# The raw groups of a graph feed-forward kernel, spread over every fourth round; GpSimd's loop holds four rounds

### What does this kernel compute?

```python
x = x + relu((segment_sum(layernorm(x)[src], dst) + layernorm(x)) @ weight1)
t = layernorm(x)
# two experts per node by the router, weights by a softmax
y = t + sum over e of combine[:, e] * (gelu(t @ w1[e] + b1[e]) @ w2[e] + b2[e])
x = x + y
```

### What was edited?

The 12 raw groups become the eighth groups of rounds 0, 4, ... 44. GpSimd gathers seven slots in those rounds and eight in the others; its two loops over rounds become one loop of 12 passes whose body has four rounds, with the last slot of the last round behind it. TensorE computes raw_at from the round's number instead of stepping it. TensorE and the sync engine wait for the eighth slot's rows by a count computed in a register once a round (last_slot_rows).

```diff
@@ -52,10 +52,11 @@
 LN_TILES = 7
 LN_BATCHES = TILES // LN_TILES
 LN_BUFFERS, T_BUFFERS = 4, 2
-RAW_GROUPS, RAW_TILES = 12, 6
+RAW_GROUPS, RAW_TILES, RAW_EVERY = 12, 6, 4
 RAW_BATCHES = RAW_GROUPS * CHUNKS // RAW_TILES
 assert RAW_BATCHES * RAW_TILES == RAW_GROUPS * CHUNKS and RAW_BATCHES == SLOTS
 ROW_SLOTS = SLOTS - 1
+assert ITERS == RAW_GROUPS * RAW_EVERY + 1 and RAW_EVERY == 4
 PREFETCH = 5
 MAXES = 2 * D
 assert MAXES >= GROUPS + SLOTS
@@ -229,6 +230,11 @@
 
             return count, load, left
 
+        def last_slot_rows(engine, into, it):
+
+            engine.reg_mov(into, ((it * (RAW_EVERY - 1) + (RAW_EVERY - 1)) >> 2) + RAW_GROUPS)
+            engine.reg_alu(into, into, it + 1, ALU.max)
+
         def wait_table(engine):
 
             for k in range(T_BUFFERS):
@@ -266,7 +272,8 @@
                              xb[i * LN_BUFFERS + k]).then_inc(x_in[k], 16)
 
             sp.dma_start(raw_idx[:, :].rearrange("p (g c) -> p g c", c=CHUNKS),
-                         src.rearrange("(g u) p c -> u p g c", u=SLOTS)[SLOTS - 1, :, 0:RAW_GROUPS, :]
+                         src[0:RAW_GROUPS * RAW_EVERY * SLOTS].rearrange(
+                             "(g u) p c -> u p g c", u=RAW_EVERY * SLOTS)[SLOTS - 1]
                          ).then_inc(raw_idx_in, 16)
             over_batches(sp, load_x)
             for u in range(SLOTS):
@@ -279,7 +286,8 @@
                             (b1_sb[:, :], b1), (b2_raw[0:8, :], b2), (b2_raw[32:40, :], b2), (b2_raw[64:72, :], b2)):
                 sp.dma_start(buf, ap).then_inc(consts, 16)
             wait_table(sp)
-            tile, unit, summed, limit = (sp.alloc_register(f"sp_{r}") for r in ("tile", "unit", "summed", "limit"))
+            tile, unit, summed, limit, last_rows = (sp.alloc_register(f"sp_{r}") for r in (
+                "tile", "unit", "summed", "limit", "last_rows"))
             count, load_ends, ends_left = end_counts(sp, "sp")
 
             def lone_wait(sem, value):
@@ -335,6 +343,7 @@
             sp.reg_mov(summed, 0)
             with sp.Fori(0, ITERS) as it:
                 load_ends(it)
+                last_slot_rows(sp, last_rows, it)
                 sp.reg_mov(limit, pairs_ready())
                 with sp.If(sp.snap(unit) < sp.snap(limit)):
                     next_unit()
@@ -342,7 +351,8 @@
 
                     if u == SLOTS - 1:
                         lone_wait(idx_in[u], (it + 1) * 16)
-                    sp.wait_ge(row_in[u], (it + 1) * (16 * CHUNKS))
+                    landed = it + 1 if u < SLOTS - 1 else sp.snap(last_rows, min_val=RAW_GROUPS, max_val=ITERS)
+                    sp.wait_ge(row_in[u], landed * (16 * CHUNKS))
                     sp.dma_start(idx[:, u * CHUNKS:(u + 1) * CHUNKS],
                                  src[(it + 1) * SLOTS + u]).then_inc(idx_in[u], 16)
                     store_sums(u)
@@ -392,16 +402,19 @@
                         into, None, table,
                         bass.IndirectOffsetOnAxis(ap=idx[:, c:c + 1], axis=0)).then_inc(row_in[u], 16)
 
+            def gather_round(it, slots):
+                for u in range(slots):
+                    pool.wait_ge(slot_free[u], it)
+                    gather(it, u)
+
             for u in range(ROW_SLOTS):
                 gather(0, u)
-            with pool.Fori(1, RAW_GROUPS) as it:
-                for u in range(ROW_SLOTS):
-                    pool.wait_ge(slot_free[u], it)
-                    gather(it, u)
-            with pool.Fori(RAW_GROUPS, ITERS) as it:
-                for u in range(SLOTS):
-                    pool.wait_ge(slot_free[u], it)
-                    gather(it, u)
+            with pool.Fori(0, RAW_GROUPS) as q:
+                for r in range(1, RAW_EVERY):
+                    gather_round(q * RAW_EVERY + r, SLOTS)
+                gather_round(q * RAW_EVERY + RAW_EVERY, ROW_SLOTS)
+            pool.wait_ge(slot_free[SLOTS - 1], ITERS - 1)
+            gather(ITERS - 1, SLOTS - 1)
 
 
         @block.vector
@@ -825,8 +838,8 @@
 
 
 
-            step1, tile1, at, bank, unit, limit, raw_at = (pe.alloc_register(f"pe_{r}") for r in (
-                "step1", "tile1", "at", "bank", "unit", "limit", "raw_at"))
+            step1, tile1, at, bank, unit, limit, raw_at, last_rows = (pe.alloc_register(f"pe_{r}") for r in (
+                "step1", "tile1", "at", "bank", "unit", "limit", "raw_at", "last_rows"))
             count, load_ends, ends_left = end_counts(pe, "pe")
             AT = RING * CHUNKS * P
 
@@ -851,7 +864,10 @@
                 pe.reg_alu(at, at, AT - 1, ALU.bitwise_and)
 
             def walk(it, u, first_round=False):
-                pe.wait_ge(row_in[u], (it + 1) * (16 * CHUNKS))
+                if u < SLOTS - 1:
+                    pe.wait_ge(row_in[u], (it + 1) * (16 * CHUNKS))
+                elif not first_round:
+                    pe.wait_ge(row_in[u], pe.snap(last_rows, min_val=RAW_GROUPS, max_val=ITERS) * (16 * CHUNKS))
                 sum_group(u, False, None if first_round and u == 0 else (u - 1) % SLOTS)
                 with pe.While(lambda: ends_left(u) > 0):
                     pe.reg_alu(bank, bank, 512, ALU.bitwise_xor)
@@ -860,9 +876,6 @@
                     sum_group(u, True)
                     pe.reg_add(tile1, tile1, 1)
                     pe.reg_sub(count[u], count[u], 1)
-                if u == SLOTS - 1:
-                    pe.reg_add(raw_at, raw_at, raw_cols)
-                    pe.reg_alu(raw_at, raw_at, RAW_GROUPS * raw_cols, ALU.min)
 
             def hidden(m, e):
 
@@ -978,6 +991,9 @@
             pe.wait_ge(w_lo, 8)
             with pe.Fori(1, ITERS) as it:
 
+                pe.reg_mov(raw_at, (it >> 2) * raw_cols + (it & (RAW_EVERY - 1)) * (RAW_GROUPS * raw_cols))
+                pe.reg_alu(raw_at, raw_at, RAW_GROUPS * raw_cols, ALU.min)
+                last_slot_rows(pe, last_rows, it)
                 pe.reg_mov(limit, (pe.snap(tile1, min_val=1, max_val=TILES + 1) - 1) >> 1)
                 with pe.If(pe.snap(unit) < pe.snap(limit)):
                     m = unit_value()
```

### What did one profiled run look like?

The page is one execution under the profiler, slowest core; times in us unless marked ns, Lnnn a source line. Parts: engine busy times, 40 slices in busy tenths (PEclk is TensorE's granted clock), DMA queues, the critical chain, the costliest instruction groups (busy, mean ns, idle before and its releaser), DMA issues.

```text
span 2127.7 us, 54589 instructions
## 1 busy us (share of the span) xinstructions
PE 1867.0 (88%) x13356; PEld 1573.5 (74%) x13357; DVE 1592.8 (75%) x4413; ACT 762.3 (36%) x1576; POOL 1507.4 (71%) x1577
## 2 busy tenths in 40 slices
PE   0035999999999999999999999999999899899899
PEld 0003888888888888888788777777778777778778
DVE  8887888878777787877777677766767666666666
ACT  5754333333333333333333333333333233233234
POOL 7367767767677777777777777777777777777750
PEclk9986999999999999999999999999999999999999
DMA  7854444444445455444444444444444444444430
GB/s 284 310 159 149 142 134 134 141 135 143 129 139 152 137 145 144 145 137 138 141 136 137 140 134 134 140 135 135 137 135 132 138 132 132 135 132 130 135 109 16
DMA packets 211690, 302.80 MB, mean 142 GB/s; under 512 B 90040, under 2 KB 157648, under 8 KB 211664
## 3 DMA queue, kind: packets, MB, share of 16 engines
q0 software_dynamic: 75264, 205.62, 33.1%
q1 hardware_dynamic: 116288, 66.48, 10.8%
q10 hardware_dynamic: 20112, 30.41, 4.1%
HBM read 263.31 MB, written 39.06 MB: 142 GB/s over the span
## 4 chain that ended last, share of the span: by engine, by line
POOL 44%; PE 30%; issue 17%; DVE 4%; DMA 2%; ACT 1%; POOLq 1%; DVEq 0%; SPq 0%; ACTq 0%
POOL arena L391 39%; PE sums L843 7%; POOL raw L391 6%; PE ps_h_even L875 5%; PE ps_h_odd L875 5%; PE ps_y_odd L891 5%; PE ps_y_even L891 5%; DMA arena<-in_x 1%; PE ps_t L917 1%; DVE stats L451 1%; PE ps_t L927 1%; DVE stats L484 1%; ACT arena L1048 1%; POOLq L376 0%; DVE arena L504 0%
## 5 line engine op out<-in xcount | busy, mean ns | idle before, releaser
L391 POOL DMA_INDIRECT arena<-feature_table,idx x1372 | 1310.6, 955 | 488.7 <-issue 412.3
L843 PE MATMUL sums<-arena,onehot 128*128 128x512 f16 x1708 | 446.8, 391 | 114.3 <-DMA arena<-feature_table,idx 51.5
L573 DVE SCALAR_TENSOR_TENSOR onehot<-node_wide,tile_base,dst_f 128x512 f32 x491 | 358.9, 747 | 108.1 <-issue 63.8
L843 PEld LDWEIGHTS sums<-arena,onehot 128*128 x1708 | 159.1, 99 | 273.3 <-issue 162.4
L1073 ACT ACTIVATE ps_h_even<-ps_h_even,b_sb 128x256 f32<-128x256 f32 x400 | 162.9, 446 | 542.7 <-PE ps_h_even L875 542.7
L1073 ACT ACTIVATE ps_h_odd<-ps_h_odd,b_sb 128x256 f32<-128x256 f32 x400 | 162.6, 447 | 527.4 <-PE ps_h_odd L875 527.4
L682 DVE TENSOR_TENSOR hid_lo<-ps_h_odd,hid_hi 128x512 fp32r<-128x512 f32 x200 | 138.1, 690 | 127.3 <-ACT hid_hi L1078 125.8
L682 DVE TENSOR_TENSOR hid_lo<-ps_h_even,hid_hi 128x512 fp32r<-128x512 f32 x200 | 137.4, 687 | 105.8 <-ACT hid_hi L1078 103.7
L875 PE MATMUL ps_h_even<-tok_hi,w_hi 128*128 128x256 f32 x800 | 196.8, 328 | 8.3 <-issue 6.5
L875 PE MATMUL ps_h_odd<-tok_hi,w_hi 128*128 128x256 f32 x800 | 189.3, 318 | 1.0 <-issue 1.0
L875 PEld LDWEIGHTS ps_h_even<-tok_hi,w_hi 128*128 128x128 f32 x800 | 136.3, 198 | 64.7 <-issue 49.5
(11 more groups left out here) (142 smaller groups left out, 3622.0 us busy)
## 6 DMA issues: line engine op xcount, KB each, us to landing
arena<-feature_table,idx POOLq DMA_INDIRECT x1372
out<-acc_out ACTq DMA_DIRECT2D x51, 256.0 KB
arena<-in_x SPq DMA_DIRECT2D x14, 896.0 KB, 7.5
feature_table<-arena ACTq DMA_DIRECT2D x14, 896.0 KB, 7.4
edge_sums<-staged SPq DMA_DIRECT2D x98, 128.0 KB
self_rows<-feature_table SPq DMA_DIRECT2D x49, 256.0 KB
agg<-edge_sums SPq DMA_DIRECT2D x49, 256.0 KB
x<-in_x SPq DMA_DIRECT2D x49, 256.0 KB
```

What stands on the lines that cost most here:

```text
L391: pool.indirect_dma_start(into, None, table, bass.IndirectOffsetOnAxis(ap=idx[:, c:c + 1], axis=0)).then_inc(row_in[u], 16)
L573: v.scalar_tensor_tensor(onehot[:, bass.ds(at, CHUNKS * P)].rearrange("p (c n) -> p c n", n=P), node_wide[:, 0:P].unsqueeze(1).to_broadcas ...
L843: mm = pe.matmul(sums[:, bass.ds(b, 2 * D)], onehot[:, bass.ds(a + j * P, P)], row, start=(first and j == 0), stop=False, skip_group_check ...
```

### How fast was the old version?

| | before |
|---|---|
| time, median of 3 | 2133.17 us (2131.03 to 2133.37) |
| the profiled execution | 2129.91 us, span 2127.7 us |
| TensorE busy | 1867.0 us, 88% of the span |
| GpSimd busy | 1507.4 us, 71%, of which gathers from the table 1450.7 us (1520 of them) |
| VectorE busy | 1592.8 us, 75% |
| ScalarE busy | 762.3 us, 36% |
| DMA | 142 GB/s over the span |
| chain that ended last | POOL 44%, PE 30%, issue 17% |

### What was expected?

TensorE's pace was taken to bind before about 614 us, GpSimd's gathers after. Of 32.5 us early GpSimd idle time, 4 us was kept: 2133 - 28.5 = 2104.5 us, predicted as 2104 us, range 2096 to 2121 us.

### What happened to the run time?

Change in run time: -1.4%.

| | before | after |
|---|---|---|
| time, median | 2133.03 us (2131.03 to 2133.37) | 2102.11 us (2100.77 to 2105.44) |
| ratio | | 0.9855, 95% interval 0.9843 to 0.9867 |
| the profiled execution | 2129.91 us, span 2127.7 us | 2101.42 us, span 2099.6 us |
| GpSimd's last gather starts | 2059.94 us | 2031.89 us |
| from there to the end | 67.8 us | 67.7 us |

A forecast was written before the change was run, and what follows sets the result against it.

The forecast's parts named there:

- The two paces: After the first stage: TensorE's pace binds before about 614 us, 1.343 us a gather; GpSimd's binds after, 1.251 us.
- The 37.6 us a round that it took for TensorE's pace: Rounds of 28 gathers ahead of 614 us: 1.343 us a gather, TensorE busy 99%, GpSimd waiting.
- The mean of 124 gathers in four rounds, 38.8 us, lies above TensorE's pace.: GpSimd's spread rounds: 38.8 us against TensorE's 37.6 and 36.7 us, so GpSimd never waits after losing its first lead.
- The sum: Whole kernel: 2133 us less 28.5 us of GpSimd's early idle time gives 2104.5 us; the 67 us tail stays.
- 32.5 us of idle time: GpSimd's early waits: 23 us in the long stretch, 7.5 us from 160 to 235 us, about 2 us between.
- 4 us kept for the start: Idle time expected to remain at the start, where GpSimd has its full one-round lead and slots must still come free.
- 7.5 us read from 160 to 235 us: GpSimd's idle time in that early stretch, taken as 75 - 54 x 1.251 us.
- Register work on TensorE is a few operations a round and falls into its slack.: TensorE's added register operations each round were claimed to be absorbed by its slack.
- TensorE's need of 36.7 us in later rounds: After 614 us: TensorE busy 92% of a 40.0 us round, so it needs 36.7 us.
- The strongest way to the other side: Four-round body slows GpSimd 0.1 us on each of 380 slots, giving back 38 us: about 2143 us; slower, chance 0.05.

### Why was the prediction right?

The prediction said 2104 us and 2102.11 us was measured. The main cause of the gain is shown: GpSimd's gathers set the end, and in the first 12 rounds, with 28 gathers each, they waited for TensorE's pace (up to 3.1 us at a time); with the raw groups spread, no gather waits longer than 0.3 us. With the raw groups in every fourth round GpSimd's idle time ahead of the gathers fell by 28.4 us and its last gather started 28.05 us earlier (2031.89 us instead of 2059.94 us), while the 1520 gathers themselves took 1450.7 us before and 1450.8 us after, and the time behind the last one stayed at 67.7 us. That the places of the raw groups do it, and not the new loop, is shown by the kernel before with the loop alone (2131.97 us) and by the new program with the raw groups in every second round (2113.06 us). The medians are 30.9 us apart and the two profiled executions, from which these rows come, 28.5 us (2129.91 and 2101.42 us).

**The two paces.** The prediction divided the run where GpSimd goes from 28 to 32 gathers a round, at 614 us, and read 1.343 us for a gather ahead of it against 1.251 us behind it. That held: 1.249 us for a gather in the early stretch of the kernel after, with no wait over the 0.3 us that stands between any two. The 37.6 us a round that it took for TensorE's pace was slightly low: the last true wait ends at 579 us, where the first round of 32 begins, so 28 gathers without a wait were in that average. By marks that recur once a round TensorE took 37.7 us on average over 13 rounds.

**The mean of 124 gathers in four rounds, 38.8 us, lies above TensorE's pace.** It held, but by a margin of 0.5 us and not of 1.2 us: over its first 13 rounds behind the first stage TensorE took 38.3 us on average in the kernel after. With the raw groups in every second round GpSimd needs 37.5 us, and the kernel took 2113.06 us; in every third, 38.4 us and 2103.37 us; in every fourth, 38.8 us and 2102.11 us.

**The sum.** 32.5 us of idle time less 4 us kept for the start gave 28.5 us; 28.05 us was measured at the last gather. That the total is so close is luck in part, because two terms were wrong by nearly the same amount. Of the 7.5 us read from 160 to 235 us about 5 us was no waiting: the 54 gathers there were busy 56.0 us, against 0.947 us each from 614 us on (1094.21 us for 1156), so 56.0 - 54 x 0.947 = 4.9 us was longer gathers, and they are in the kernel after too (57.93 us for 57, which is 4.0 us over). And of the 4 us kept for the start nothing was needed: no wait over 0.3 us stands there now.

**"Register work on TensorE is a few operations a round and falls into its slack."** This step missed, though it cost nothing here. In the early rounds, where TensorE waits for nobody, a round grew from 37.9 to 38.5 us with the change, and with GpSimd's loop changed alone it stayed at 37.9 us. Which of TensorE's new operations costs this was not tried apart. It remained hidden only because GpSimd's 38.8 us is still longer. In the kernel with the raw groups in every second round, where GpSimd needs 37.5 us, it is not hidden.

**TensorE's need of 36.7 us in later rounds.** This was too high. With the short rounds at the end of the run TensorE waited for no other engine there and took 35.7 us. A share of busy time (92% of 40.0 us) in a stretch where the engine waits counts matmuls that ran at the lower clock just behind a wait. TensorE's stretches over late rounds show it, ten of the kernel before and the 11 of that run, with 262 matmul records a round in both:

```profile
1625.70:2024.40 398.70, 367.45 (x2617) 0.97 0.46 133
1650.60:2043.40 392.80, 384.23 (x2882) 1.00 0.47 132
```

They are busy 36.7 us a round at a clock of 0.97 and 34.9 us at 1.00. The step changed nothing in the sum, as it served only to show that TensorE could follow.

**The strongest way to the other side.** A body of four rounds slowing GpSimd by 0.1 us a slot did not occur: the kernel before with that loop alone took 2131.97 us, ratio 0.9996 (0.9987 to 1.0006).

GpSimd's time for each gather sets the pace of the kernel after. The Trainium skill, "DMA: Bandwidth & Descriptors", section "SWDGE vs HWDGE vs iDMA", says that for a DMA issued from GpSimd a core of that engine computes the descriptors in software. The trace agrees in that every gather keeps GpSimd itself busy, for 947 ns on average from 614 us on (1.04 us from 160 to 235 us).

### What carries over to other kernels?

When two engines alternate as the pacemaker because a saving is bunched in one stretch, spread the saving so that the slower engine's mean need never drops below the other's pace; beyond that point a wider spread brings little (2103.37 us with every third round, 2102.11 us with every fourth). Moving the saving to the far end is not the same: the engine that follows can then be left behind, and with 11 short rounds late in the run the kernel took 2107.67 us, 5.6 us more than with every fourth; most of that is, by estimate, the 0.6 us a round that the change adds to TensorE. Measure the other engine's pace from marks that recur once a round, in a stretch where it waits for nobody, and not from its busy share.

### What did the runs show of the hardware that was not expected?

The kernel before with a third of TensorE's expert matmuls left out did not get faster in the median: 2133.04 us against 2132.35 us, though three of its ten executions took 2113 to 2116 us. Once a round TensorE paused, 4.1 us in the round at 419 us; the granted clock went from 1.00 to 0.50 (2.4 to 1.2 GHz), and eight sum matmuls then took 3.59 us, against 1.89 us for eight elsewhere in that run.

The pause goes together with the loading of instructions. From 265 to 2060 us a DMA queue of that kind carried 91 packets in this kernel, two a round, and none in the full kernel before. In the kernel after with the same products left out it carried 24, all before 710 us; with the last of them TensorE's pause fell from 4.91 to 1.69 us and its round from 39.3 to 33.8 us. So a loop can lose what its removed matmuls saved to the loading of its own instructions. What makes this loop load them again no run shows.

A lower clock is also seen behind a shorter wait for a gather in the full kernel before. Both rows are of four sum matmuls, and the granted clock was 1.00 from 1011 to 1013 us and 0.59 from 1017 to 1019 us:

```profile
1011.39 1.04 PE L843 MATMUL sums<-arena,onehot 128*128 128x512 f16 x4
...
1017.45 1.89 PE L843 MATMUL sums<-arena,onehot 128*128 128x512 f16 x4 [1.98 <-DMA arena<-feature_table,idx]
```

The Trainium skill, "TensorE: Matmul & The Clock Gate", section "Loop structure matters more than you think", warns of a loop that waits for a DMA ahead of every matmul, as its matmuls then run at half clock. Here a single wait of 1.98 us for a DMA stood ahead of the four matmuls, and their 1.89 us against 1.04 us agree with it.

The register operations that the change puts at the head of TensorE's round are counted as busy in no row, and yet in the changed kernel, which has them, a round that had no wait in it took 38.5 us instead of 37.9 us.
